# Decoder layer on one core: the swaps of k and the large weights issued by ScalarE's queue, orders searched anew

**Trace summary.** The page is one execution under the profiler, slowest core; times in us unless marked ns, Lnnn a source line. Parts: engine busy times, 40 slices in busy tenths (PEclk is TensorE's granted clock), DMA queues, the critical chain, the costliest instruction groups (busy, mean ns, idle before and its releaser), DMA issues.

```text
span 956.2 us, 44877 instructions
## 1 busy us (share of the span) xinstructions
PE 913.8 (96%) x18386; PEld 813.5 (85%) x18386; DVE 845.5 (88%) x1291; ACT 646.3 (68%) x1350; POOL 808.1 (85%) x1032
## 2 busy tenths in 40 slices
PE   5699999999999999999999999999999999999885
PEld 3587988988898899889989998998898899889763
DVE  4679999999999999999999999999999999999752
ACT  2155676777677677767777777677677767767763
POOL 1467888889998989999889999988998999888855
PEclk9799999999999999999999999999999999999996
DMA  4643454343344433334444333444433345443100
GB/s 128 145 103 94 116 121 113 95 101 90 95 120 117 119 96 92 95 90 115 118 118 101 96 95 88 109 118 118 111 95 95 88 100 121 115 113 96 44 12 15
DMA packets 81810, 95.83 MB, mean 100 GB/s; under 512 B 14560, under 2 KB 64864, under 8 KB 81760
## 3 DMA queue, kind: packets, MB, share of 16 engines
q1 hardware_dynamic: 81760, 95.12, 40.9%
HBM read 15.37 MB, written 4.19 MB: 20 GB/s over the span
## 4 chain that ended last, share of the span: by engine, by line
PE 90%; ACT 3%; POOL 2%; issue 1%; SPq 1%; DMA 1%; DVE 1%; POOLq 0%; ACTq 0%; DVEq 0%
PE bank L450 12%; PE slot L475 11%; PE slot L443 7%; PE slot L458 6%; PE slot L434 6%; PE slot L405 6%; PE slot L407 6%; PE slot L406 6%; PE slot L468 5%; PE slot L413 3%; PE slot L414 3%; PE slot L415 3%; PE slot L422 2%; PE bank L580 1%; PE bank L501 1%
## 5 line engine op out<-in xcount | busy, mean ns | idle before, releaser
L405 PE MATMUL slot<-xnT_split,w_hi 128*128 128x256 f32 x512 | 156.7, 306 | 7.6 <-POOL xnT_split L1152 5.0
L407 PE MATMUL slot<-xnT_split,w_lo 128*128 128x256 f32 x512 | 146.0, 285 | 0.0
L406 PE MATMUL slot<-xnT_split,w_hi 128*128 128x256 f32 x512 | 145.7, 285 | 0.0
L450 PE MATMUL bank<-wo,oT 128*128 128x128 f32 x1024 | 124.7, 275 | 2.4 <-ACT oT L865 1.6
L450 PEld LDWEIGHTS bank<-wo,oT 128*128 128x128 f32 x1024 | 121.9, 192 | 5.6 <-issue 2.9
L405 PEld LDWEIGHTS slot<-xnT_split,w_hi 128*128 128x128 f32 x512 | 98.7, 193 | 8.6 <-ACT v L802 3.1
L406 PEld LDWEIGHTS slot<-xnT_split,w_hi 128*128 128x128 f32 x512 | 99.3, 194 | 0.1
L407 PEld LDWEIGHTS slot<-xnT_split,w_lo 128*128 128x128 f32 x512 | 98.0, 191 | 0.0
L443 PEld LDWEIGHTS slot<-pT,v 64*64 64x64 f32 x4096 | 67.1, 134 | 26.6 <-issue 26.6
L881 DVE TENSOR_TENSOR q_cos<-slot,rope_c 128x1024 f32<-128x1024 f32 x64 | 77.4, 1210 | 2.5 <-PE slot L407 1.9
L881 DVE TENSOR_TENSOR q_sin<-slot,rope_s 128x1024 f32<-128x1024 f32 x64 | 77.7, 1214 | 2.1 <-issue 1.4
(11 more groups left out here) (169 smaller groups left out, 2858.7 us busy)
## 6 DMA issues: line engine op xcount, KB each, us to landing
q_swap<-q_sin SPq DMA_DIRECT2D x256, 128.0 KB, 2.3
k_swap<-k_sin SPq DMA_DIRECT2D x256, 128.0 KB, 2.3
xv<-xnT_split SPq DMA_DIRECT2D x64, 128.0 KB, 2.3
x_in<-in_x SPq DMA_DIRECT2D x64, 64.0 KB, 1.8
x_res<-in_x SPq DMA_DIRECT2D x64, 64.0 KB, 1.8
ctxT<-in_ctx_t SPq DMA_DIRECT2D x64, 64.0 KB, 1.9
out_y<-y SPq DMA_DIRECT2D x64, 64.0 KB, 1.6
probs<-in_w_q SPq DMA_DIRECT2D x1, 512.0 KB, 3.5
```

Source lines behind the costliest of these rows:

```text
L405: mm(cols, hi, xnT_hi, start=True, stop=False)
L406: mm(cols, hi, xnT_lo, start=False, stop=False)
L407: last = mm(cols, lo, xnT_hi, start=False, stop=True)
L450: last = mm(psum[:, 0:D], oT[t.par][:, pair, :], wo[:, pair, :], start=pair == 0, stop=pair == PAIRS - 1)
```

**Old kernel.**

| what | value |
|---|---|
| time, median of 3 runs (lowest to highest) | 957.11 us (954.3 to 962.16) |
| the profiled execution: its own time, its span | 958.12 us, 956.2 us |
| PE busy | 913.8 us, 96% |
| DVE busy | 845.5 us, 88% |
| POOL busy | 808.1 us, 85% |
| ACT busy | 646.3 us, 68% |
| chain that ended last | PE 90%, ACT 3%, POOL 2% |
| DMA issues of q_swap and k_swap, by SP | 256 each, 2.3 us from issue to landing |

**Task.**

```python
x = x + attn(layernorm(x), W_qkv, W_out)         # 16 heads of 64, rotary embedding on q and k, causal mask, softmax
x = x + xattn(layernorm(x), ctx, ctx, Wq, ...)   # 16 heads of 8, softmax over the 64 positions of ctx, biases
x = x + clip(layernorm(x) @ sign(w).T * scale + bias, -100, 100)   # w >= 0 gives +1, else -1
```

**Patch.** SP no longer issues the swaps of k and the loads of w_q, w_k and w_v; ACT does. All five engines have a new order of work in the step, the products take turns in PSUM in another order, and with it the sets of waits and some stages are others (PE, ACT, DVE and POOL run `run(..., 5)` in place of 6, SP 7 in place of 6). The number of products, of elementwise instructions and of DMAs per tile stays. In the setup PE centres w_q before it turns the rotary tables, and w_k only after the first transposes of x. The diff, cut (the new order of the other engines is left out, ACT's is shown around the swaps):

```diff
-        V_A, Q0, SCORES_A, Q1, SCORES_B = range(5)
-        in_slot0 = [(2, 0, a_v), (1, 1, d_q0sin), (2, 0, d_sub), (1, 1, d_q1), (2, 1, d_sub)]
...
+        Q0, SCORES_A, ATTEND_B, C_PROBS_T_B, Q1, SCORES_B = range(6)
+        in_slot0 = [(1, 1, d_q0), (2, 0, d_sub), (3, 1, a_oT), (4, 1, a_cpT), (1, 1, d_q1), (2, 1, d_sub)]
+        C_PROBS_T_A, C_ATTEND_A, PROBS_T_B, C_SCORES_A, V_B, PROBS_T_A, ATTEND_A = range(7)
...
+        V_A, K0, K1, C_ATTEND_B, C_SCORES_B = range(5)
+        in_slot2 = [(2, 0, a_v), (1, 1, d_k0), (1, 1, d_k1), (4, 1, a_coT), (3, 1, d_csub)]
...
         def _(sp):
             sp.dma_start(ident[:], ident_in).then_inc(ident_loaded, 16)
-            sp.dma_start(w_raw[0], w_q).then_inc(w_in[0], 16)
...
-            sp.dma_start(w_raw[1], w_k).then_inc(w_in[1], 16)
...
-            sp.dma_start(w_raw[2], w_v_in).then_inc(w_in[2], 16)
...
-                    sp.sem_inc(s_to_k0)
-                    swap(k_swap[0], k_sin[0], k0_swapped)
...
-                    sp.sem_inc(s_to_k1)
-                    swap(k_swap[1], k_sin[1], k1_swapped)
...
+            pe.wait_ge(centre_ready, 1)
+            centred(SPLIT_ORDER[0])
             pe.wait_ge(rope_loaded, 4 * 16)
...
-            for of in SPLIT_ORDER[0:2]:
-                centred(of)
-            run(pe, step, 6)
+            run(pe, step, 5)
...
         def _(act):
...
+            def swap_k(to, of, done):
+
+                for at in range(0, P, HD):
+                    first, second = slice(at, at + HD // 2), slice(at + HD // 2, at + HD)
+                    act.dma_start(to[first, :], of[second, :]).then_inc(done, 16)
+                    act.dma_start(to[second, :], of[first, :]).then_inc(done, 16)
+
...
+                if b1.exists():
+                    act.wait_ge(d_k0sin, b1.n + 1)
+                    act.sem_inc(a_to_k0)
+                    swap_k(k_swap[0], k_sin[0], k0_swapped)
+                if a3.exists():
+                    act.wait_ge(d_csub, a3.n + 1)
+                    nc.scalar.activation(cexps[a3.par][:], cexps[a3.par][:], ACT.Exp, scale=float(CHD) ** -0.5).then_inc(a_cexp, 1)
...
+                if b1.exists():
+                    if not b1.looped:
+                        act.wait_ge(d_k1sin, b1.n + 1)
+                    act.sem_inc(a_to_k1)
+                    swap_k(k_swap[1], k_sin[1], k1_swapped)
+                if b3.exists():
+                    act.wait_ge(d_csub, b3.n + 1)
...
+            act.dma_start(w_raw[0], w_q).then_inc(w_in[0], 16)
+            act.dma_start(w_raw[1], w_k).then_inc(w_in[1], 16)
+            act.dma_start(w_raw[2], w_v_in).then_inc(w_in[2], 16)
+            run(act, step, 5)
```

More of the change, by code:

```diff
@@ L321, in step @@
             def step(s):
-                a0, b0, a2, b2, a3, b3 = (s.tile(*at) for at in ((0, 0), (0, 1), (2, 0), (2, 1), (3, 0), (3, 1),))
-                a6, b6 = (s.tile(*at) for at in ((6, 0), (6, 1),))
+                a0, b0, a1, b1, a2, b2 = (s.tile(*at) for at in ((0, 0), (0, 1), (1, 0), (1, 1), (2, 0), (2, 1),))
+                a3, b3, a6, b7 = (s.tile(*at) for at in ((3, 0), (3, 1), (6, 0), (7, 1),))
+                if b7.exists():
+                    if not b7.looped:
+                        sp.wait_ge(g_y, b7.n + 1)
+                    sp.sem_inc(s_to_y)
+                    sp.dma_start(out[bass.ds(b7.n * P, P), :], y[b7.par][:]).then_inc(y_stored[b7.par], 16)
+                if b2.exists():
+                    sp.wait_ge(d_q1sin, b2.n + 1)
+                    sp.sem_inc(s_to_q1)
+                    if b2.exists(2):
+                        sp.wait_ge(g_q1, b2.n - 1)
+                    sp.sem_inc(s_to_q1)
+                    swap(q_swap[1], q_sin[1], q1_swapped)
+                if a3.exists():
+                    if not a3.looped:
+                        if a3.exists(2):
+                            sp.wait_ge(t_ck, a3.n - 1)
+                    sp.sem_inc(s_to_ctx)
+                    sp.dma_start(ctxT[a3.par][:], ctx_t[:, bass.ds(a3.n * P, P)]).then_inc(ctx_loaded[a3.par], 16)
                 if a0.exists() and a0.exists(2):
@@ new lines, in step @@
+                if b3.exists():
+                    sp.sem_inc(s_to_res)
+                    sp.dma_start(x_res[b3.par][:], x[bass.ds(b3.n * P, P), :]).then_inc(res_loaded[b3.par], 16)
+                if b0.exists() and b0.exists(2):
+                    if not b0.looped:
+                        if b0.exists(2):
+                            sp.wait_ge(a_xn[0], b0.n - 1)
+                    sp.sem_inc(s_to_x)
+                    sp.dma_start(x_in[b0.par][:], x[bass.ds(b0.n * P, P), :]).then_inc(x_loaded[b0.par], 16)
@@ L360, in step @@
[L360 to L371, removed]
@@ new lines, in step @@
+                if a4.exists():
+                    if not a4.looped:
+                        pe.wait_ge(*read_out(in_slot1, C_PROBS_T_A, s))
+                    pe.wait_ge(g_cprobs, a4.n + 1)
+                    transposes(c_probs_t_psum_a, cprobs[a4.par]).then_inc(t_cpT, 1)
+                if a2.exists():
+                    pe.wait_ge(*read_out(in_slot2, V_A, s))
+                    if not a2.looped:
+                        pe.wait_ge(x_moved[a2.par], a2.landed)
+                    if not a2.exists(2):
+                        pe.wait_ge(v_split, 1)
+                    projection(v_psum_a, a2).then_inc(t_v, 1)
@@ new lines, in step @@
+                if a3.exists():
+                    pe.wait_ge(*read_out(in_bank1, C_K_A, s))
+                    if not a3.exists(2):
+                        pe.wait_ge(rest_in, ALL_REST)
+                    mm(c_k_psum_a[:, 0:P], cwk[:], ctxT[a3.par][:], start=True, stop=True).then_inc(t_ck, 1)
+                if a2.exists():
+                    pe.wait_ge(*read_out(in_slot0, SCORES_A, s))
+                    if not a2.exists(2):
+                        pe.wait_ge(act_setup, 1)
+                    if not a2.looped:
+                        pe.wait_ge(g_q1, a2.n + 1)
+                        pe.wait_ge(g_k0, a2.n + 1)
+                    pe.wait_ge(g_k1, a2.n + 1)
+                    pe.sem_inc(t_to_s)
+                    masks(scores_psum_a)
+                    scores(scores_psum_a, a2).then_inc(t_s, 1)
@@ new lines, in step @@
+                if b3.exists():
+                    pe.wait_ge(*read_out(in_slot1, PROBS_T_B, s))
+                    if not b3.looped:
+                        pe.wait_ge(g_probs, b3.n + 1)
+                    transposes(probs_t_psum_b, probs[b3.par]).then_inc(t_pT, 1)
+                if a5.exists():
+                    pe.wait_ge(*read_out(in_bank1, FFN_A, s))
+                    if not a5.exists(2):
+                        pe.wait_ge(rest_split, 1)
+                    if not a5.looped:
+                        pe.wait_ge(a_x2T, a5.n + 1)
+                    mm(ffn_psum_a[:, 0:D], x2nT[a5.par][:], fw[:], start=True, stop=True).then_inc(t_ffn, 1)
@@ L680, in step @@
                     scores(scores_psum_b, b2).then_inc(t_s, 1)
+                if b5.exists():
+                    pe.wait_ge(*read_out(in_bank0, FFN_B, s))
+                    if not b5.exists(2):
+                        pe.wait_ge(rest_split, 1)
+                    pe.wait_ge(a_x2T, b5.n + 1)
+                    mm(ffn_psum_b[:, 0:D], x2nT[b5.par][:], fw[:], start=True, stop=True).then_inc(t_ffn, 1)
+                if b3.exists():
+                    if not b3.looped:
+                        pe.wait_ge(*read_out(in_bank1, X1_T_B, s))
+                    pe.wait_ge(a_xn[1], b3.n + 1)
+                    transpose(x1_psum_b[:, 0:P], xn[1][b3.par][:], ident[:]).then_inc(t_x1T, 1)
+                if b4.exists():
+                    pe.wait_ge(*read_out(in_slot2, C_ATTEND_B, s))
+                    pe.sem_inc(t_to_co)
+                    cross_attend(c_attend_psum_b, b4).then_inc(t_co, 1)
                 if b0.exists():
@@ L693, in step @@
                 if a2.exists():
-                    pe.wait_ge(*read_out(in_slot1, PROBS_T_A, s))
+                    if not a2.looped:
+                        pe.wait_ge(*read_out(in_slot1, PROBS_T_A, s))
                     pe.wait_ge(g_probs, a2.n + 1)
                     transposes(probs_t_psum_a, probs[a2.par]).then_inc(t_pT, 1)
+                if b4.exists():
+                    pe.wait_ge(*read_out(in_bank0, C_OUT_B, s))
+                    pe.wait_ge(a_coT, b4.n + 1)
+                    mm(c_out_psum_b[:, 0:D], coT[b4.par][:], cwo[:], start=True, stop=True).then_inc(t_cout, 1)
+                if b3.exists():
+                    pe.wait_ge(*read_out(in_bank1, C_V_B, s))
+                    if not b3.exists(2):
+                        pe.wait_ge(rest_in, ALL_REST)
+                    mm(c_v_psum_b[:, 0:D], ctxT[b3.par][:], cwv[:].rearrange("p a c -> p (a c)"),
+                       start=True, stop=True).then_inc(t_cv, 1)
+                if b3.exists():
+                    if not b3.looped:
+                        pe.wait_ge(*read_out(in_slot2, C_SCORES_B, s))
```

(170 more changed lines are left out.)

848 lines of the change are left out of this document (303 added, 545 removed).

**Outcome.** Slower: a run takes 1.4% more time than it did.

The changed kernel takes 971.92 us (median of 4 runs, 968.74 to 973.35) against 956.64 us before (median of 4). The ratio over the runs is 1.0143, with a 95% interval of 1.0117 to 1.0169; the quotient of the two medians alone is 1.0160. The profiled execution took 968.74 us, the fastest of the four, and has a span of 966.8 us; the profiled execution before has one of 956.2 us. So the traces show 10.6 us of the 15.3 us by which the medians differ; the other 4.7 us stand in no trace.

What follows compares the result with a forecast made beforehand. The prediction took TensorE to bound the kernel, with gains only at the edges: 957 - 2.4 (swaps) - 2 (earlier weights) = 952.6, near 953 us. Its range was 938 to 973 us.

Steps and rivals of the forecast that it cites:

- The steady part taken as unchanged: Loop, 500 to 850 us: TensorE busy all 350.00 us and no TensorE instruction removed, so the steady part can't get shorter.
- The fill's 2.4 + 2 us: Fill: up to 2.4 us from k's swaps issued beside q's, and 2 us counted for the weights' earlier start.
- the term for the weights: Fill: weights start beside the loads of x and the rotary tables, which may give another 1 to 3 us.
- the 2.4 us of the swaps: Fill: k's four swaps on ScalarE's queue beside q's four take up to 4 x 0.59 = 2.4 us off the path.
- The drain keeps its chain.: End of the kernel: its chain stays as it is, and nothing is counted for it.
- ScalarE's price of 4.7 us a step in two blocks of 2.4 us: Loop: eight issues a step hold ScalarE if each costs what SyncE's does, 151 us in all; idle time covers them.
- The other side: Loop: a block delays one eviction a step, TensorE stands 0.6 us, giving 972 us; slower by over 1% had chance 0.27.

**Why the prediction was wrong.**

**What decides the time.** The main cause of the 15 us is the new order of TensorE's own work: the loop's step went from 27.73 to 28.19 us, while nothing it computes changed. Over the 27 steps from the sixth to the 60th output projection that adds 12.2 us. The fill gave 4.6 us back and the end took 2.9 us more, which makes up the 10.6 us between the two profiled executions; the other 4.7 us between the medians stand in no trace. Of the 0.46 us a step, 0.20 us is the turn of the loop, its branch, which the new order puts between attend (64 short matmuls) and a projection: with the turn alone moved to behind the transposes of the probabilities, the step was 27.98 us. Nearly all of the remaining 0.26 us fits the products on small array tiles (64x64, 64x32, 32x64), which stand among the full-size ones in six groups a step in place of four. Splitting them into six groups in the kernel before, by moving two short products whose data are ready, cost 0.23 us a step (27.73 to 27.96 us; 956.65 to 965.22 us). That this size carries over to the changed kernel is supported from the other side: with the turn moved and one group less, its stretch from v's projection to the scores lost 0.21 us, though the step lost only 0.09 us, because a feed-forward product behind it took 0.10 us longer. How the last few hundredths split between other gaps wasn't tried.

**The steady part taken as unchanged.** The prediction argued that PE was busy for 350.00 of 350.00 us and that the change removes no TensorE instruction, so that the loop can't get shorter; its sum then put the loop's change at nothing. This step failed: the loop got 0.46 us a step longer, 12.2 us in all. The busy share counts a matmul as busy until its modelled end, so gaps of 0.1 to 0.3 us between starts vanish in it. PE was busy for 348.32 of 350 us after the change too, with a step 0.46 us longer. The order had a price of its own, and PE's list in the whole change holds both parts of it: the last product of PE's step became attend, and cross-attend and scores no longer stood side by side. The Trainium skill, "TensorEngine Tiling (Array Packing)", Key Properties, says that a change of tiling mode drains the engine. What the trace shows fits that: the same short product takes 0.22 us between full-size products and 0.33 us behind small tiles. The prediction did not price that.

**The fill's 2.4 + 2 us.** The prediction took 2.4 us for the swaps of q and k issued side by side by two queues and 2 us for earlier weights. The sixth output projection starts 4.6 us earlier (125.94 to 121.37 us), so the sum came out, but in good part by luck. 2.7 us were already won at the first projection of q (15.90 to 13.17 us), ahead of any swap. That fits the term for the weights, but the setup's order changed with them, and the two weren't parted. At the first scores the lead was still 2.7 us (40.12 to 37.43 us), and with the swaps of k given back to SyncE alone they came at 36.64 us: up to there the second queue shows no gain. Another 1.6 us of the lead arose where the granted clock was 0.73 before and 1.00 after (from the first scores to the first output projection), a term that the prediction doesn't have. With the swaps given back the sixth output projection came at 123.36 us, 2.0 us later than in the changed kernel, but with a clock of 0.93 in place of 1.00 between 50 and 75 us. So the 2.4 us of the swaps are not shown; what they are worth stays open.

**"The drain keeps its chain."** From the 60th output projection to the end it took 80.4 us before and 83.3 us after, 2.9 us more, 2.5 of them ahead of the last output projection. The prediction counted nothing here, and the cause of the 2.9 us wasn't tried.

**ScalarE's price of 4.7 us a step in two blocks of 2.4 us.** The issues do take that long. But ScalarE did not stand still for them. ACT's timeline of the changed kernel, its queue's issues among its work:

```profile
518.18 0.46 ACT L743 ACTIVATE ck_j<-bank,cbk_j,jmask 128x128 f32<-128x128 f32 x1
518.35 0.51 ACTq L724 DMA_DIRECT2D k_swap<-k_sin  x1
...
519.85 0.42 ACT L750 ACTIVATE xn<-x_in,rstd_x 128x128 f32<-128x128 f32 x1
520.18 0.61 ACTq L725 DMA_DIRECT2D k_swap<-k_sin  x1
520.91 1.06 ACT L761 ACTIVATE cexps<-cexps 128x1024 f32<-128x1024 f32 x1 [0.64 <-issue]
```

Six activations, four of L743 and two of L748 and L750, run while the four transfers are issued; the block lasts 2.44 us (518.35 to 520.79), and the engine is idle for only 0.64 us, up to its next activation. Beside the step's other block ScalarE stands idle for 1.7 us, but for a result of DVE, and just as long with the swaps on SyncE. The Trainium skill, "Perfetto Trace Analysis", Sequencer Loop, says that the sequencer pushes engine instructions into a queue and goes on to the next; this trace agrees. And TensorE's step doesn't depend on it: with the swaps of k issued by SyncE again the kernel took 971.28 us, against 971.92 us, and its step was 28.18 us.

**The other side.** The prediction's strongest way to a slower kernel was an eviction delayed by ScalarE, 0.6 us a step, giving 972 us. The time came out there, at 971.92 us, but by luck and not by that mechanism: taking ScalarE's issues away left the step at 28.18 us and the time at 971.28 us. The time also lies inside the predicted range of 938 to 973 us only at the end that this rival set. A right number for a rival proves nothing about its cause.

**What to carry to other kernels.**

When an engine is busy all the time, a new order of its work still has a price: read it from start to start of the same product in two places, not from the busy share. On TensorE, keep products of small tiles together (one more group cost 0.15 to 0.21 us here at the place where it stood), and let the loop turn where the branch costs nothing (here behind eight transposes, not behind attend's 64 short matmuls). But move a product only if its data and its bank are free at the new place, since one such wait (0.70 us in each step, with the values' product one place earlier) costs more than several changes of tile size.

**What the runs showed of the hardware.**

- The turn of a loop, with a compare-and-branch of 208 ns on TensorE's queue, is free behind eight 128x128 transposes here. Behind 64 matmuls of 64x64, about 17 ns apart (1.09 us for 64), it costs 0.20 us. The eight transposes take 0.87 us with the turn behind them and without it.
- The issue of a 128 KB swap transfer takes 0.5 to 0.6 us on ScalarE's queue in the loop, the same as on SyncE's. It costs ScalarE far less where its queue holds work ahead: 0.64 us idle in a block of 2.44 us.
- The clock that TensorE is granted in the fill differs between kernels that differ only in the loop's order: between 50 and 75 us it was 1.00 in the changed kernel and 0.93 with only the loop's turn moved. There TensorE had first stood idle for longer, and then, from 62.1 to 65.3 us, it had half the clock; the clock's share of the 2.7 us by which the sixth output projection came later was about 1.5 us. Together with 2.2 us more at the end, that hid nearly all of a gain of 5.1 us in the loop in the one profiled execution.
